# Stacked bf16 score operands: row copies by DMA in place of selection products

### Which function is being tuned?

```python
q = (x @ Wq).reshape(b, n, h, dh).transpose(0, 2, 1, 3)     # h = 8 heads of dh = 16
k = (x @ Wk).reshape(b, n, h, dh).transpose(0, 2, 1, 3)
v = (x @ Wv).reshape(b, n, h, dh).transpose(0, 2, 1, 3)
dots = jnp.einsum('bhnd,bhmd->bhnm', q, k) * SCALE
top_dots, top_inds = jax.lax.top_k(dots, TOPK)              # TOPK = 32
attn = jax.nn.softmax(top_dots, axis=-1)
...
out = out.transpose(0, 2, 1, 3).reshape(b, n, h * dh)
return out @ Wo + bo
```

### Which lines change?

The two selection tiles, the products with them and the evictions of their results go. SyncE's queue copies the same rows from `w.parts` to `w.q` and `w.k`: for each group of four heads 2 x 6 x 4 = 48 copies of 16 rows x 1024 bf16. The late ones of an image are issued when the last transposed scores of the image before are made (end of quarter 0), the early ones of the next image when its third parts are ready and quarter 2's transposed scores are made. The image's store is issued between the two.

```diff
-        self.stack_q = sb("w_stack_q", [P, HEADS, 3, DEPTH], BF16)
-        self.stack_k = sb("w_stack_k", [P, HEADS, 3, DEPTH], BF16)
...
-    def stack_pe(c):
-        which, h, k = chunk(c)
-        stack = (w.stack_q, w.stack_k)[which]
-        for part in range(3):
-            last = nc.tensor.matmul(banks[stack_bank(c)][0:DEPTH, :], stack[:, h, part, :],
-                                    w.parts[:, which, part, half(k)], start=(part == 0), stop=(part == 2))
-        last.then_inc(s.stacked, 1)
...
-    def stack_early_act(act, b, c):
-        act.wait_ge(s.stacked, b * CHUNKS + (c + 1))
-        nc.scalar.activation(stack_to(c), banks[stack_bank(c)][0:DEPTH, :], ACT.Copy).then_inc(s.stack_out_act, 1)
...
+    def stack_sp(sp, b, g):
+
+        for which, (to, parts) in enumerate(((w.q, PARTS_Q), (w.k, PARTS_K))):
+            for term, part in enumerate(parts):
+                for h in range(4 * g, 4 * g + 4):
+                    sp.dma_start(to[DH * term:DH * term + DH, h, :], w.parts[DH * h:DH * h + DH, which, part, :])\
+                        .then_inc((s.stack_early, s.stack_late)[g], 16)
...
         if phase == 1:
             if i == 0:
                 values_pe(PAIR[0], 1)
-            stack_late_pe(pe, b, i)
...
-            elif i >= 8:
-                for c in (2 * (i - 8), 2 * (i - 8) + 1):
-                    stack_early_pe(pe, ahead, c)
...
-            elif i >= 8:
-                stack_early_act(act, ahead, 2 * (i - 8))
...
-            elif i >= 8:
-                stack_early_dve(dve, ahead, 2 * (i - 8) + 1)
...
         if phase == 0 and scored:
-            stacks_ready(pe, b)
+            hold(pe, s.stack_early, (b + 1) * STACKED)
...
         if phase == 2:
-            hold(pe, s.stack_out_late, (b + 1) * (CHUNKS - EARLY))
+            hold(pe, s.stack_late, (b + 1) * STACKED)
...
+    def body_sp(sp, b, back, front):
+        if back:
+            hold(sp, s.scores_t, b * 128)
+        stack_sp(sp, b, 1)
+        if back:
+            sp_image(sp, b - 1)
+        if front:
+            hold(sp, s.third_parts, b * 4 + 8)
+            hold(sp, s.scores_t, b * 128 + 64)
+            stack_sp(sp, b + 1, 0)
+
     def fast_sp(sp):
-        with sp.Fori(0, B) as b:
-            sp_image(sp, b)
+        sp.wait_ge(s.third_parts, 4)
+        stack_sp(sp, 0, 0)
+        body_sp(sp, 0, False, True)
+        with sp.Fori(1, B - 1) as b:
+            body_sp(sp, b, True, True)
+        body_sp(sp, B - 1, True, False)
+        sp_image(sp, B - 1)
```

More of the change, by code:

```diff
@@ L1105, in load_weights @@
         block = ctx.enter_context(nc.Block())
-        pads = (w.wo[:], w.lora_a[:], lora_bt, w.select[:], w.stack_q[:], w.stack_k[:])
+        pads = (w.wo[:], w.lora_a[:], lora_bt, w.select[:])
         @block.gpsimd
@@ L1124, in _ @@
             n = 1
[L1125 to L1130, removed]
             pool.wait_ge(selected, n)
@@ L1204, in __init__ @@
         self.third_parts = sem("third_parts")
[L1205 to L1208, removed]
+        self.stack_early = sem("stack_early")
+        self.stack_late = sem("stack_late")
         self.v_out = sem("v_out")
@@ L1256, in image_pass @@
     first = B if general else 0
-    CHUNKS = 2 * HEADS * 2
-    EARLY = CHUNKS // GROUPS
+    STACKED = 16 * 4 * (len(PARTS_Q) + len(PARTS_K))
     GATE_STEPS = 13
@@ L1427, in front_pe @@
         values_pe(EXTRA, 0)
-        for c in range(EARLY):
-            stack_early_pe(pe, b, c)
     def front_act(act, b, n):
@@ L1437, in front_act @@
         values_act(act, b, EXTRA, 0)
-        for c in range(0, EARLY, 2):
-            stack_early_act(act, b, c)
     def front_dve(dve, b, n):
@@ L1448, in front_dve @@
             third_parts_dve(dve, b, which)
-        for c in range(1, EARLY, 2):
-            stack_early_dve(dve, b, c)
     def where(u):
@@ L1719, in sp_image @@
     def sp_image(sp, b):
-        sp.wait_ge(s.finished, b + 1)
+        hold(sp, s.finished, b + 1)
         sp.dma_start(out_dram[:, bass.ds(b - first, 1), :], w.t[:].rearrange("p (m n) -> p m n", m=1)).then_inc(s.stored, 16)
@@ L1786, in beside_act @@
                 values_act(act, b, PAIR[0], 1)
-            stack_late_act(act, b, i)
             if back:
@@ L1981, in general_pe @@
             front_pe(pe, b, b * 2)
-            stacks_ready(pe, b)
             hold(pe, s.v_out, b * 2 + 1)
+            hold(pe, s.first_rests, b * 4 + 4)
             values_pe(PAIR[0], 1)
-            for n in range(CHUNKS - EARLY):
-                stack_late_pe(pe, b, n)
-            hold(pe, s.stack_out_late, (b + 1) * (CHUNKS - EARLY))
+            for done in (s.stack_early, s.stack_late):
+                hold(pe, done, (b + 1) * STACKED)
             hold(pe, s.v_out, b * 2 + 2)
@@ L2018, in general_act @@
             values_act(act, b, PAIR[0], 1)
-            for n in range(CHUNKS - EARLY):
-                stack_late_act(act, b, n)
             for u in range(UNITS):
@@ L2062, in general_sp @@
         with sp.Fori(B, 2 * B) as b:
+            hold(sp, s.third_parts, b * 4 + 4)
+            for g in range(GROUPS):
+                stack_sp(sp, b, g)
             sp_image(sp, b)
```

### Where does the old version spend its time?

One profiled execution on the slowest core, in us unless ns is written; L12 is line 12 of the kernel. 1 busy time (PEld: TensorE's weight loads), 2 busy tenths in 40 slices (PEclk: granted clock), 3 DMA queues, 4 the chain that ended last, 5 costly groups with the idle time before them and its releaser, 6 DMA issues. The chain is left out here.

```text
span 9334.6 us, 604193 instructions
## 1 busy us (share of the span) xinstructions
PE 8227.5 (88%) x266349; PEld 4441.4 (48%) x266732; DVE 5465.7 (59%) x15245; ACT 3963.6 (42%) x7646; POOL 1955.6 (21%) x2042
## 2 busy tenths in 40 slices
PE   3899999999998779478759999999999999999998
PEld 2677777777776667367632222222222222222222
DVE  4677777777776447533245555555555555555554
ACT  3455555555554335144424343444343444343443
POOL 0555555555555235100000000000000000000000
PEclk9999999999999889689869999999999999999999
DMA  0000000000000000000000000000000000000000
GB/s 36 1 0 0 0 0 0 0 0 0 0 0 0 0 0 0 2 1 0 30 11 1 3 3 3 1 3 3 3 3 3 1 3 3 3 3 3 1 3 5
DMA packets 9761, 32.01 MB, mean 3 GB/s; under 512 B 1525, under 2 KB 3130, under 8 KB 9274
## 3 DMA queue, kind: packets, MB, share of 16 engines
q1 hardware_dynamic: 9274, 26.02, 0.7%
HBM read 17.63 MB, written 8.39 MB: 3 GB/s over the span
## 5 line engine op out<-in xcount | busy, mean ns | idle before, releaser
L1932 DVE MAX8 w_best<-psum 128x8 f32<-128x128 f32 x8192 | 1724.4, 283 | 1289.5 <-PE psum L1465 1244.0
L1915 ACT ACTIVATE w_exp<-psum 128x512 f32<-128x512 f32 x2048 | 1221.0, 596 | 2387.0 <-PE psum L1474 2384.7
L1484 PE MATMUL psum<-w_exp,w_v 128*32 128x512 f32 x4096 | 2096.1, 610 | 1.0 <-ACT w_inverse L1517 1.0
L499 PE MATMUL psum<-e_prod_u,e_j 32*32 32x64 f32 x49152 | 769.4, 216 | 30.3 <-ACT e_prod_u L579 25.1
L499 PEld LDWEIGHTS psum<-e_prod_u,e_j 32*32 32x32 f32 x49152 | 707.6, 106 | 182.5 <-issue 182.5
L1474 PE MATMUL psum<-w_q,w_k 99*128 99x512 bf16 x2048 | 789.8, 386 | 1.4 <-ACT w_q L1499 1.4
L1465 PE MATMUL psum<-w_k,w_q 96*128 96x512 bf16 x2048 | 628.0, 389 | 156.2 <-DVE w_best L1932 114.0
L1484 PEld LDWEIGHTS psum<-w_exp,w_v 128*32 128x32 f32 x4096 | 277.0, 108 | 757.2 <-issue 757.2
L653 POOL TENSOR_TENSOR e_diag<-odd,e_eye 128x512 f32<-128x512 f32 x384 | 488.2, 1271 | 561.7 <-PE psum L473 523.6
L547 ACT ACTIVATE e_square<-e_off 128x512 bf16<-128x512 f32 x384 | 242.0, 630 | 844.2 <-POOL e_off L657 844.2
L1465 PEld LDWEIGHTS psum<-w_k,w_q 96*128 96x128 bf16 x2048 | 121.5, 97 | 993.4 <-issue 990.0
(11 more groups left out here) (282 smaller groups left out, 11628.4 us busy)
## 6 DMA issues: line engine op xcount, KB each, us to landing
odd<-in_x SPq DMA_DIRECT2D x1, 8192.0 KB, 23.3
even<-in_x SPq DMA_DIRECT2D x1, 8192.0 KB, 23.6
out<-w_t SPq DMA_DIRECT2D x16, 512.0 KB, 2.6
w_hid<-in_fc SPq DMA_DIRECT2D x2, 256.0 KB
w_wo<-in_wo SPq DMA_DIRECT2D x8, 8.0 KB
w_wq<-in_wq SPq DMA_DIRECT2D x1, 64.0 KB
w_wk<-in_wk SPq DMA_DIRECT2D x1, 64.0 KB
w_wv<-in_wv SPq DMA_DIRECT2D x1, 64.0 KB
```

Source lines behind the costliest of these rows:

```text
L499: last = nc.tensor.matmul(halves(e.pair[:, k // HALF, :])[rows, :, to], e.j[rows, cols], e.prod_u[rows, :, cols], start=True, stop=True)
L1484: nc.tensor.matmul(banks[7][slot(j), :], w.v[:, kt, 4 * g + j, :], w.exp[x % 4][:], start=(kt == 0), stop=(kt == KT - 1)).then_inc(s.weigh ...
L1915: nc.scalar.activation(w.exp[x % 4][:], banks[4 + x % 2], ACT.Exp).then_inc(s.exp_done, 1)
L1932: last = nc.vector.max(w.best[:, i, o, :], banks[o // 4][:, P * (o % 4):P * (o % 4) + P])
```

### How long did it take before?

| what | value |
|---|---|
| time, median of 3 runs | 9320.89 us (9319.95 to 9331.5) |
| time of the profiled execution, and its span | 9336.33 us, 9334.6 us |
| PE busy | 8227.5 us, 88% |
| DVE busy | 5465.7 us, 59% |
| ACT busy | 3963.6 us, 42% |
| store of an image (512 KB), issue to landing | 2.6 us |
| DMA, mean rate over the span | 3 GB/s |

### What happened to the run time?

Faster: a run takes 2.7% less time than it did.

| what | before | after |
|---|---|---|
| time, median | 9326.15 us (9319.95 to 9331.5) | 9077.6 us (9074.8 to 9079.77) |
| profiled span | 9334.6 us | 9073.1 us |
| period of an image, mean of 13, from store to store | 280.3 us | 262.5 us |

The ratio is 0.9734, 95% interval 0.9717 to 0.975: 248.5 us, or 2.7%, less, between the medians of four runs each (the 9320.89 us of the kernel before, from which the forecast was reckoned, was the median of three). The forecast was 9020 us.

What follows compares the result with a forecast made beforehand. TensorE was taken to set the pace where the change acts. 20 us an image, about 310 us over 16 images, less 12 us for the first: 9321 - 310 + 12, about 9020 us, range 8965 to 9130.

Steps and rivals of the forecast that it cites:

- 20 us an image: TensorE's steps with stacked chunks: removing 32 chunks at 0.69 us saves 22 us an image at most, counted as 20.
- 9 forecast: Second quarter, 16 chunks, one a step: 9 of 11 us saved, as the shorter step won't hide VectorE's previous-image work.
- 11 forecast: End of the fourth quarter: 16 chunks go, two a step, at 0.69 us each.
- it lands just in time, with about 5 us to spare: Loop's turn: the early set needs about 25 us; 24 us of steps plus some 6 us of turning and jump are there.
- 0.46 us a copy: SyncE's queue: issue price from eight issues of 16 rows in 3.67 us, so 48 copies need 22 us.
- The term of the slower case: At 1.3 us a copy the early set needs 62 us; TensorE stands 32 us an image, about 9500 us; slower 0.08.
- The first image was forecast to lose 12 us: Early stack of the first image, nothing beside it: its 48 copies take about 12 us longer than its 16 chunks.

### Why was the prediction right in its direction and 58 us short?

The main cause of the faster kernel is that TensorE, which sets the pace, no longer makes the 96 selection products of an image. With the products put back on TensorE beside the copies, and no evictions, the time returned to 9352.5 us, 1.0015 times that of the kernel before; the evictions that VectorE and ScalarE were rid of gave some 2.3 us of an image, by the lengths of its quarters 1 and 3 (148.8 us in place of 151.1). The gain was rightly sized: 20 us an image was forecast from 0.69 us a chunk of three products; of the four quarters (the phases of the code) of an image, quarter 1 shrank by 10.0 us (9 forecast, as 2 of the 11 were thought to be lost beside VectorE's other work; half of that was not) and quarter 3 by 10.9 us (11 forecast). The sum also had no term for the copies disturbing the engines while they run, and none was needed: with all copies of the later images left out, the kernel took 9073.3 us, 0.9712 of the kernel before, no less than with all of them issued a little sooner (9066.3 us, 0.9713).

The step that failed is the loop's turn, "it lands just in time, with about 5 us to spare". It held two faults:

- The issue was mis-sized. It was taken as 0.46 us a copy from eight weight loads; the copies from on-chip memory took 0.63 us, and three of the 48 in the early set 1.1 to 1.7 us, beside 16 KB packets of the queue that brings code; 0.68 us on average. So 48 of them took 32.5 us, not 22, and landed 34 us after their start, where about 30 us were there, as forecast. TensorE stood 7.4 us at the turn in place of 5.0 (2.5 at its jump and 2.5 for VectorE). The term of the slower case, "if one copy holds the queue for 1.3 us", was the right mechanism at half its size. With eight copies more, the period grew by another 5.7 us, 0.72 us each.
- A cost was left out that no row of the transfers shows: the change also shortened VectorE's program, and its jump to the loop's head then took 5.5 to 6.1 us in place of 3.2 to 3.8. Issuing q's copies sooner removed the wait for copies and gained nothing in the period (262.65 us against 262.49), as VectorE's jump then held TensorE; with no copies after the first image at all the jump took 5.5 to 6.3 us too. With small fillers in VectorE's code as well (sixteen copies of two elements that nobody reads, eight of them in the loop), the jump took 3.2 to 4.2 us and the period was 260.0 us.

The two delays lie side by side, so they cost 3.1 us an image together, not their sum: 11.5 us from TensorE's last product to the third pair of scores before, 14.5 after. Over 15 images that is 46 us, the largest of the terms behind the missing 58, but it does not close the sum: the quarters 1 and 3 gave 0.9 us an image more than forecast, some 14 us, the first image lost some 5 us more, and in the last two intervals between stores, where the last turn has no jump to hide the wait, 10.4 us came back with q's copies sooner. What is left lies within the 11.5 us by which the times of the kernel before differ among themselves. Taking away the wait for copies alone left the period as it was; VectorE's delay was not taken away alone. Taking away both gave a ratio of 0.9674, which on the time before, 9326 us, is 9022 us, and a period 20.3 us below that of before, where 20 us an image were forecast. That 9022 meets the forecast's 9020 us so closely is in part luck, as the 14 us more and the 5 us less were still in it.

The first image was forecast to lose 12 us, as nothing runs beside its early set of copies (by the forecast's own terms, 25 us of copies less 11 us of chunks, it is 14). TensorE idled 33.2 us for it; before, the chunks took 16.5 us from the last product with v to the first scores (4799.69 to 4816.22): 16.7 us lost. The whole wait could not be seen in the sum, as the weights' loading began 12.7 us sooner in the profiled run: 4.0 us of it are the two clears of the selection tiles that go (2.02 us each), the rest lies ahead of all code that was changed, and is no more than the 11.5 us by which the times of the kernel before differ among themselves.

The Trainium skill, "Runtime: NRT & Kernel Launch", section "Instruction fetch mechanics", says that a taken branch whose target is outside the current window of code "forces a DMA fetch of the target page before execution can continue", and that code is fetched in blocks of 16 KiB. This agrees with the gaps here: they stand only where the loop jumps (at the last image, reached without a jump, VectorE's gap was 0.42 us in the kernel before), and the queues that bring code moved 0.06 MB in 9 us around one of them, where q's copies were issued sooner; the packets of one of these queues (q8) are of 16 KB, those of the other (q14) of 8 KB. Before the change the same stretch had 0.07 MB beside a gap of 3.2 us, so the amount of code does not tell the two gaps apart. That the position of the code in such blocks is what makes 3.3 or 5.8 us of it is how I read the page, and was not shown.

The same skill, "DMA: Bandwidth & Descriptors", section "Anatomy of one DMA — SWDGE (gpsimd) path", puts the fixed cost of a transfer at about 2.0 us, most of it the way to completion. The median from issue to landing of the copies, 2.0 us, agrees, though they were issued by SyncE and not by GpSimd; it was no part of what went wrong.

### What carries over to other kernels?

Work that is moved from the engine that sets the pace to copies costs what its issues cost: count them, take the price from a copy between the same memories, and compare the sum with the stretch between the last input and the first use, not with the whole period. At the turn of a loop several engines can stand at their jumps beside a late transfer (here TensorE 2.5 us and VectorE 3.2 us or more), so a wait seen there is worth only what the next longest delay leaves of it: measure it from the last useful instruction to the first steady step. A change that only shortens one engine's program can move the price of its jump, as it did here, and the profile shows this as idle time that waits for nothing.

### What did the runs show of the hardware that was not expected?

- A copy of 16 rows within on-chip memory held SyncE's queue for 0.63 us whether its rows had 2 KB, 1 KB or 512 B; a load of 16 rows of 512 B from HBM held it for 0.46 us. The copies that took longer, 1.0 to 1.8 us (56 of 1536), all overlapped a 16 KB packet of the queue that brings code.
- VectorE's jump back to the head of the loop cost 3.2 to 3.8 us before the change, 5.5 to 6.3 us in three kernels whose VectorE program was shorter (with copies early enough, with none, and with TensorE's products back), and 3.2 to 4.2 us once it was filled up again: 2.6 us of the period for sixteen tiny instructions of code, eight of them in the loop.
- 96 copies an image, at a DMA share of 0.10 in the quarter that they fall in, left TensorE's step at 3.03 us.
